# Attention on one core: TensorE makes the scores one unit ahead of the transposes and the values

## The diff under test

At step u TensorE now makes the scores of u+1 ahead of the transposes of u-3 and the values of u-5. The scores of a sequence's unit 0 are made in the last step of the sequence before, after the wait for that sequence's rows; only the first sequence makes its unit 0 ahead of its steps. The waits, the number of banks and the order of all other engines stay.

```diff
+        def rows_ready(b):
+            for loaded in self.rows_loaded:
+                pe.wait_ge(loaded, 2 * 16 * (b + 1))
+
...
         def one(b, j, first, last):
             next_banks = [] if last else banks(b + 1, 1 - j)
 
-            for loaded in self.rows_loaded:
-                pe.wait_ge(loaded, 2 * 16 * (b + 1))
+            if first:
+                rows_ready(b)
+                scores(b, j, 0)
             for step in self.steps(last):
-                if step < UNITS:
-                    scores(b, j, step)
+                if step + 1 < UNITS:
+                    scores(b, j, step + 1)
+                elif step + 1 == UNITS and not last:
+                    rows_ready(b + 1)
+                    scores(b + 1, 1 - j, 0)
                 for b_, _, u in self.unit(b, j, step - self.LAG_T, first):
                     transposes(b_, u)
                 for b_, j_, u in self.unit(b, j, step - self.LAG_PV, first):
```

## The program it belongs to

```python
# layer 0
scores = einsum('bhqd,bhkd->bhqk', qh, kh) * scale
scores = clip(scores, -CLAMP, CLAMP) * decay          # decay: by distance of query and key
scores = clip(scores, -CLAMP, CLAMP)
x = x + einsum('bhqk,bhkd->bhqd', softmax(scores), vh) @ Wo

# layer 2 (G: a parabola over the keys, its centre and width made from the query)
scores = einsum('bhqd,bhkd->bhqk', q, k) / sqrt(D) + G
x = x + einsum('bhqk,bhkd->bhqd', softmax(scores), v) @ wo + bo

# layer 3 (rk2, rv2: tables by the clipped distance of query and key)
attn = softmax((einsum('bhqd,bhkd->bhqk', q, k) + einsum('bhqd,qkd->bhqk', q, rk2)) / scale)
x = x + (einsum('bhqk,bhkd->bhqd', attn, v) + einsum('bhqk,qkd->bhqd', attn, rv2)) @ Wo.T + bo
```

## Baseline

| | before |
|---|---|
| median of 3 runs | 3562.67 us (3551.53 to 3573.31) |
| profiled execution, its own time | 3567.13 us |
| its span in the profile | 3565.3 us |
| PE (TensorE matmul) busy | 2737.2 us, 77% |
| DVE (VectorE) busy | 2380.0 us, 67% |
| ACT (ScalarE) busy | 1817.9 us, 51% |
| POOL (GpSimd) busy | 1096.7 us, 31% |

### One profiled run, no edit

One profiled execution on the slowest core, in us unless ns is written; L12 is line 12 of the kernel. 1 busy time (PEld: TensorE's weight loads), 2 busy tenths in 40 slices (PEclk: granted clock), 3 DMA queues, 4 the chain that ended last, 5 costly groups with the idle time before them and its releaser, 6 DMA issues. The chain is left out here.

```text
span 3565.3 us, 70512 instructions
## 1 busy us (share of the span) xinstructions
PE 2737.2 (77%) x17730; PEld 1978.2 (55%) x17730; DVE 2380.0 (67%) x8156; ACT 1817.9 (51%) x4276; POOL 1096.7 (31%) x1397
## 2 busy tenths in 40 slices
PE   4888888643766739999999578849688888889585
PEld 2555555432355626666666467734465566557585
DVE  5888888845454448888888722343588888888523
ACT  3666666503321138777777334423577777763121
POOL 2222222102115431111110271631555445520535
PEclk9965555555678955555555599969555555559698
DMA  3112211095006722111111177826455555546365
GB/s 84 37 35 44 44 35 35 18 421 247 0 31 179 196 60 46 36 36 36 36 36 36 64 212 196 226 75 273 109 137 134 134 132 135 127 113 101 119 185 154
DMA packets 499678, 388.29 MB, mean 109 GB/s; under 512 B 168150, under 2 KB 452412, under 8 KB 497492
## 3 DMA queue, kind: packets, MB, share of 16 engines
q1 hardware_dynamic: 485076, 356.11, 36.4%
q0 software_dynamic: 14336, 29.39, 2.8%
HBM read 183.70 MB, written 201.65 MB: 108 GB/s over the span
## 5 line engine op out<-in xcount | busy, mean ns | idle before, releaser
L552 ACT ACTIVATE scratch<-scratch 128x256 f32<-128x256 f32 x1536 | 695.9, 500 | 511.4 <-POOL scratch L736 223.5
L424 PE MATMUL bank<-ident,scratch 128*128 128x128 f32 x3072 | 829.3, 423 | 101.3 <-DVE scratch L620 84.7
L424 PEld LDWEIGHTS bank<-ident,scratch 128*128 128x128 f32 x3072 | 536.8, 212 | 414.3 <-ACT scratch L552 207.2
L620 DVE SCALAR_TENSOR_TENSOR scratch<-bank,scratch 128x512 f16<-128x512 f32 x768 | 524.2, 683 | 36.9 <-ACT scratch L560 23.9
L413 PE MATMUL bank<-keep 48*128 48x256 bf16 x1536 | 452.0, 396 | 65.8 <-issue 52.4
L443 PEld LDWEIGHTS bank<-scratch 128*128 128x128 f16 x6144 | 332.3, 113 | 111.9 <-DVE scratch L626 57.4
L560 ACT ACTIVATE scratch<-bank 128x512 f16<-128x512 f32 x512 | 297.9, 582 | 83.1 <-PE bank L424 68.4
L443 PE MATMUL bank<-scratch 128*128 128x27 bf16 (+1 forms) x6144 | 309.2, 186 | 40.2 <-DVE scratch L626 36.4
L2131 POOL DMA_INDIRECT scratch<-answers,scratch x224 | 211.9, 946 | 264.6 <-DMA answers<-scratch 176.0
L336 POOL CAST scratch<-scratch 128x512 bf16<-128x512 f32 x192 | 102.4, 534 | 579.6 <-ACT scratch L885 486.6
L909 ACT ACTIVATE scratch<-w_iota,scratch 128x256 f32<-128x256 f32 x512 | 275.2, 589 | 1.6 <-DVE scratch L937 1.6
(11 more groups left out here) (270 smaller groups left out, 4273.2 us busy)
## 6 DMA issues: line engine op xcount, KB each, us to landing
numerators<-scratch SPq DMA_DIRECT2D x256, 168.0 KB, 3.0
keep<-operand_rows SPq DMA_DIRECT2D x192, 192.0 KB, 4.3
arena<-in_experts SPq DMA_DIRECT2D x142, 256.0 KB
arena<-in_experts SPq DMA_DIRECT2D x107, 322.0 KB
relative_keys<-scratch SPq DMA_DIRECT2D x32, 832.0 KB, 3.5
dispatched<-arena SPq DMA_DIRECT2D x5, 5120.0 KB, 39.0
answers<-arena SPq DMA_DIRECT2D x5, 5120.0 KB, 100.1
operand_rows<-scratch SPq DMA_DIRECT2D x96, 192.0 KB, 2.1
```

Of the source, the lines that this page charges most:

```text
L424: ins = pe.transpose(self.b_tr[u % 2][:, (e * QT + kt) * P:(e * QT + kt + 1) * P], self.p[:, u % P_RING, e, self.pad + kt * P:self.pad + ( ...
L552: ins = act.activation(self.p[:, u % P_RING, e, self.numbers], self.s[:, u % S_RING, e, :], ACT.Exp, bias=self.ext[:, u % S_RING, e:e + 1] ...
L620: dve.scalar_tensor_tensor(self.pT[:, slot, 1, :], self.b_tr[u % 2][:, :], NUMERATOR_SCALE, self.pT[:, slot, 0, :], ALU.mult, ALU.subtract ...
```

## A guess before measuring

The prediction took a loop closed within one unit of the second attention stage, 3.1 us a unit, to decide. Its terms -45 + 20 + 150 gave +125 us, so 3690 us, range 3635 to 3755.

## Measured

New time over old: 1.0445, so slower.

| | before | after |
|---|---|---|
| median | 3565.36 us of 4 runs (3551.53 to 3573.31) | 3721.51 us of 4 runs (3716.92 to 3729.43) |
| ratio to before | | 1.0445, 95% interval 1.0406 to 1.0483 |
| span of the profiled execution | 3565.3 us | 3715.1 us |

The kernel became 4.4% slower. (The median of the kernel before is now of four runs.) Lines behind the change moved: 424 is now 428, 443 is 447, 461 is 465, and the lines of the other engines (613, 620, 799, 926, 1220) stand 8 further down (621, 628, 807, 934, 1228).

What follows compares the result with a forecast made beforehand.

Steps and rivals of the forecast that it cites:

- -45 us for layer 0: First attention stage: with scores ready a unit early, most of VectorE's other 54 us of waiting should go; -45 us.
- +150 for layer 2: Second stage: a loop closed within one unit, 3.1 us against 2.67, costs 115 us; longer projections add 35.
- +20 for layer 3: Third stage: 12 us of VectorE's score waits can go, but TensorE's lost lead around projections costs more; +20 us by estimate.
- What projections add to the loop: Second stage: projections longer than TensorE's gap of about 1.2 us add some 2 us to each of 16 sequences, +35.
- the lost lead: Third stage: TensorE asks for the previous unit's weighing before transposing, losing its lead around projections; within the +20 us.
- The way to the other side: Second stage: with TensorE idler or at full clock the loop does not bind; 3520 us; held unlikely, faster by over 0.5% 0.07.

## Afterwards

### Why the prediction was right, and where its sizes were off

The prediction was 3690 us (3635 to 3755), slower; the kernel took 3721.51 us, from 3565.36. The forecast was a sum over three stages, -45 us for layer 0, +150 for layer 2 and +20 for layer 3, or +125. The traces show -29, +169 and +7, or +147 for the three and +150 for the whole. The mechanism that decides was forecast rightly; the sizes missed by 16, 19 and -13 us, so the total is closer than they are partly by luck.

- **The main cause: a loop of one unit in layer 2.** There TensorE's scores need a bank that is free only once VectorE has weighed the unit that stood in it, two units back; VectorE weighs only after it has taken that round's turned numerators; and these need TensorE's transposes. With the scores one unit ahead and the transposes behind them in TensorE's queue, all of it must pass within one unit: 3.12 us in the trace, against 2.55 us a unit before (649.9 us between the first and last of 256 scores). The stage went from 649.9 to 818.5 us with hardly more busy time (VectorE 538 and 547 us, TensorE 599 and 595). With the transposes ahead of the scores, which are still a unit ahead, it took 632.2 us and the kernel as long as before the change (ratio 1.001); with VectorE weighing before it takes, 655.7 us (ratio 1.0001); with one more operation of 0.69 us moved into the loop, 990.9 us (ratio 1.0954). This is shown, and it was the step that decided the forecast.
- **The size in layer 2 was low: +150 forecast, +169 measured.** The loop was right (3.1 us forecast). The pace of before was taken from one stretch of 40 us with 2.67 us a unit; over the whole stage it was 2.55. The forecast also multiplied 0.45 us by 256 where 3.1 less 2.67 is 0.43, some 5 us too much. What projections add to the loop was put at 2 us a sequence; 818.5 less 255 times 3.12 leaves 23 us, or 1.4, with the few faster units at full clock taken off it.
- **Layer 0 became 29 us shorter, where 45 were forecast.** VectorE's waits for scores went as expected: without the 21.4 us of the start, from 53.9 to 7.0. But VectorE then met waits that had been hidden behind them. Three groups of VectorE in layer 0 before the change (clip of the scores, left-over, sums of the values; busy, mean ns, then idle before and what ended it):

```profile
L799 DVE TENSOR_SCALAR scratch<-bank 128x512 f32<-128x512 f32 x255 | 175.4, 688 | 92.2 <-PE bank L413 75.3 <-DVE scratch L807 0.2
L620 DVE SCALAR_TENSOR_TENSOR scratch<-bank,scratch 128x512 f16<-128x512 f32 x250 | 169.8, 679 | 0.0
...
L626 DVE TENSOR_REDUCE scratch<-bank 128x144 f32<-128x432 f32 x31 | 18.6, 601 | 0.0
```

  And the same three after it:

```profile
L807 DVE TENSOR_SCALAR scratch<-bank 128x512 f32<-128x512 f32 x254 | 174.8, 688 | 49.5 <-PE bank L413 28.4
L628 DVE SCALAR_TENSOR_TENSOR scratch<-bank,scratch 128x512 f16<-128x512 f32 x250 | 170.0, 680 | 6.6 <-ACT scratch L568 6.5
...
L634 DVE TENSOR_REDUCE scratch<-bank 128x144 f32<-128x432 f32 x31 | 18.7, 604 | 9.0 <-PE bank L447 9.0
```

  There are now 9.0 us for the values (line 634) and 6.6 for the taken numerators (628), and 21.1 us ahead of line 807 that no releaser explains (16.9 before). 47 less 9.0, 6.6 and 4.2 is 27. The step that missed is how much of the removable wait reaches the end of the stage: 45 of 54 us were counted, and 29 came. In the three other runs in which the scores stay ahead of the transposes layer 0 was about as short (589.1, 597.1 and 593.9 us).

  With the transposes ahead of the scores layer 0 took 617.5 us, so there it is that very place of the scores that gives the gain. In that run VectorE waits 1.9 us for scores once in each sequence, where TensorE makes the projections of queries and keys (lines 705 and 706) and then the transposes ahead of these scores:

```profile
218.33 1.20 PE L705 MATMUL bank<-scratch,w_Wq 128*128 128x256 f32 x2
...
219.46 1.22 PE L706 MATMUL bank<-scratch,w_Wupk 32*128 32x256 f32 x2
220.61 1.11 PE L428 MATMUL bank<-ident,scratch 128*128 128x128 f32 x4
221.65 0.60 PE L413 MATMUL bank<-keep 48*128 48x256 bf16 x2
...
222.44 0.69 DVE L807 TENSOR_SCALAR scratch<-bank 128x512 f32<-128x512 f32 x1 [1.93 <-PE bank L413]
```

  The clock does not explain it: a transpose of layer 0 took 428 ns in the mean in that run and 421 before, but in the run with the left-over moved into the loop of layer 2, which leaves layer 0 as in the changed kernel, it took 419, and layer 0 was as short as 597.1 us.

- **Layer 3 became 7 us longer, where 20 were forecast.** TensorE does wait for the weighing there (109.4 us in 152 waits, line 413 on line 1228). But the turned numerators are taken by ScalarE, and the left-over that VectorE makes ahead of a weighing is that of a unit transposed a step earlier, so the loop goes over two units and does not set the pace. The forecast priced the lost lead too high. VectorE's wait for scores fell by 10.8 us, and its wait for the projected output (line 648 on 465, 640 on 461 before) rose from 12.6 to 30.4. With the transposes ahead of the scores the stage took 659.4 us, as before the change.
- **The way to the other side, full clock in the loop, was set aside for a reason that does not hold.** The forecast's strongest counter-case was that at full clock the loop does not bind; it was held unlikely because a scores matmul took the same 0.30 us at a granted clock of 1.00 and of 0.50. Elsewhere in layer 0 of the changed kernel the two take 0.39 us and four transposes 0.66 in place of 0.60 and 1.11 (below). Layer 2 has a few short stretches like that too (line 413 alone, then the timeline):

```profile
1510.00:1514.70 4.70, 0.78 (x4) 0.22 (x4) 1.00 0.22 61
```

```profile
1510.02 0.39 PE L413 MATMUL bank<-keep 48*128 48x256 bf16 x2
...
1512.46 0.39 PE L413 MATMUL bank<-keep 48*128 48x256 bf16 x2 [1.07 <-DVE scratch L934]
1512.78 0.66 PE L428 MATMUL bank<-ident,scratch 128*128 128x128 f32 x4
...
1514.91 0.60 PE L413 MATMUL bank<-keep 48*128 48x256 bf16 x2 [0.75 <-DVE scratch L934]
```

  The loop takes 2.45 us there in place of 3.12, and TensorE still waits for the weighing: at full clock the loop is shorter, not open. So the counter-case was right that the clock matters, since 2.45 lies below the 2.55 us a unit of before; the loss of 169 us is that of a stage whose granted clock was 0.53 in the mean, before and after. What either order would take at a lasting full clock no run shows.

The Trainium skill, "Perfetto Trace Analysis", section "Optimization Strategy", advises to look for the gap on the engine concerned, the semaphore behind it and what could raise that earlier, and says that one gap that keeps repeating can mean too few buffers. Here VectorE's wait for transposes came 247 times (243.9 us). With the same two banks it fell to 76 waits (76.7 us) when TensorE made the transposes first, and to 47 (34.8 us) when VectorE weighed first: here another order was enough, and no buffer was added.

### What to carry to other kernels

Before work is moved ahead in one engine's queue, follow each wait that it takes along to what stands behind it in the same queue, and close the loop: add the links, and divide by the number of units that the loop spans; if that exceeds the pace of now, the move costs the difference at every unit, however idle the engines are. The same helper can close such a loop in one of its callers and not in the others, so count it for each (here 3.12 us in one unit in layer 2, while in layer 3 the loop goes over two units). Such a loop can be opened from either end without another buffer: what waits goes behind what is waited for on TensorE, or the releasing operation goes first on VectorE. Here either took back the whole loss (ratios 1.001 and 1.0001), and neither made the kernel faster than it was.

### What the runs showed of the hardware that was not expected

The granted clock at the start of the trace is not what the matmuls show. In the changed kernel's layer 0, line 428 alone (length, PE, PEld busy, PEclk, DMA share, GB/s):

```profile
84.00:90.00 6.00, 3.26 (x12) 2.15 (x12) 1.00 0.71 96
209.00:210.00 1.00, 1.00 (x4) 0.67 (x4) 0.50 0.00 0
211.00:212.00 1.00, 0.66 (x4) 0.42 (x4) 1.00 0.00 0
```

And its timeline, TensorE alone:

```profile
84.40 1.09 PE L428 MATMUL bank<-ident,scratch 128*128 128x128 f32 x4
...
208.43 0.61 PE L413 MATMUL bank<-keep 48*128 48x256 bf16 x2
208.96 1.11 PE L428 MATMUL bank<-ident,scratch 128*128 128x128 f32 x4
...
211.03 0.39 PE L413 MATMUL bank<-keep 48*128 48x256 bf16 x2
211.34 0.66 PE L428 MATMUL bank<-ident,scratch 128*128 128x128 f32 x4
```

At 84 us the record says 1.00 and four transposes take 1.09 us, as at 0.50; at 211 us it says 1.00 as well and they take 0.66. So the 1.00 of the first stretch is no evidence of 2.4 GHz; the durations there are those of 1.2 GHz, and they decide. In the run with the transposes ahead of the scores the record said 1.00 over all of layer 0, with four transposes in 1.06 to 1.12 us. The Trainium skill, "TensorE: Matmul & The Clock Gate", section "Seeing it yourself", warns that the recorded clock events have been seen to be unreliable; by these rows the trace agrees.
